# Three small jobs moved between the engines of a transformer's attention layers: a row-minimum subtraction, a length split and the issue of small DMAs

### Which function is being tuned?

```python
def _L1_attn_ref(x, wq, bq, wk, bk, wv, bv, wo, bo):
    NUM_HEADS = 16
    ...
    q2 = jnp.sum(q * q, axis=-1)
    k2 = jnp.sum(k * k, axis=-1)
    qk = jnp.einsum('bhid,bhjd->bhij', q, k)
    d2 = jnp.maximum(q2[..., :, None] + k2[..., None, :] - 2.0 * qk, 1e-12)
    attn = jax.nn.softmax(-jnp.sqrt(d2), axis=-1)
    out = jnp.einsum('bhij,bhjd->bhid', attn, v)
    ...
```

```python
    attn = jnp.einsum('bhnd,bhmd->bhnm', q, k)
    attn = jax.nn.softmax(attn, axis=-1)
    out = jnp.einsum('bhnm,bhmd->bhnd', attn, v)
```

### What was edited?

1. Layer 1: GpSimd subtracts the row minimum for all eight pairs of a batch, not four; ScalarE takes each pair's exponential in one instruction of 1024 columns, not half of the pairs in four of 256.
2. Layer 1: the second and third part of the squared lengths are made by VectorE (a cast and a subtraction, both from SBUF to SBUF) instead of GpSimd.
3. Layer 1: the two DMAs of the lengths into QS and KS are issued by ScalarE, right behind its copy of them, instead of SP; ScalarE waits for its own copy first, and that copy now also waits for the batch before's transfers and for the buffer's old scores.
4. Layers 2 and 3: the DMA of the row maxima is issued by ScalarE behind its copy instead of GpSimd, in the same manner.

```diff
--- before.py
+++ after.py
@@ -606,18 +606,11 @@
                     pool.wait_ge(rooted, 2 * b + 1)
                     nc.gpsimd.tensor_tensor(rstd[:], veps[:], mhalf[:], ALU.pow).then_inc(rooted, 1)
 
-                def send_max(b):
-                    pool.wait_ge(nm_ready, b + 1)
-                    after(pool, nm_in, 16 * b)
-                    pool.dma_start(QS[ROWS:RUN, b % NBUF, :, :], nmT[:, b % 2, :]).then_inc(nm_in, 16)
-
                 for s in range(FIRST, LAST + 4):
                     if (b := at(s, QK_AT + 3)) is not None:
                         split_qk(b)
                     if (b := at(s, H + 1)) is not None:
                         split_max(b)
-                    if (b := at(s, NM_AT + 1)) is not None:
-                        send_max(b)
                     if (b := at(s, OT_AT - 4)) is not None:
                         add_out_bias(b)
                     if (b := at(s, Y_AT + 3)) is not None:
@@ -794,8 +787,10 @@
 
                 def take_max(b):
                     act.wait_ge(nm_psum, b + 1)
-                    after(act, nm_in, 16 * (b - 1))
+                    after(act, nm_in, 16 * b)
                     nc.scalar.activation(nmT[:, b % 2, :], psA[:].rearrange("p a b -> p (a b)").bitcast(BF16)[0:PARTS * H, 0:SEQ], ACT.Copy).then_inc(nm_ready, 1)
+                    act.wait_ge(nm_ready, b + 1)
+                    act.dma_start(QS[ROWS:RUN, b % NBUF, :, :], nmT[:, b % 2, :]).then_inc(nm_in, 16)
 
                 for s in range(FIRST, LAST + 4):
                     if (b := at(s, X_AT + 1)) is not None:
@@ -885,7 +880,6 @@
     U = H // 2
     W = 2 * TB * SEQ
     BY_SCALAR = ()
-    BY_POOL = (0, 2, 4, 6)
     SLOTS = NB * H
     UNITS = NB * U
     ROOT_AT, SUB_AT, EXP_AT, TURN_AT, HALF = H, H + 1, H + U, H + U + 1, U // 2
@@ -1001,18 +995,9 @@
                         sp.dma_start(KS[rows, buf, :, :].rearrange("r h n -> r (h n)"),
                                      scratch["k"][i, a].rearrange("(c h) n -> c (h n)", h=H).unsqueeze(0).to_broadcast([PARTS, HD, H * SEQ])).then_inc(stacked[i], 16)
 
-                def lengths(b):
-                    sp.wait_ge(n2t_ready, b + 1)
-                    after(sp, n2_in, 32 * b)
-                    after(sp, scored, H * (b - NBUF + 1))
-                    sp.dma_start(QS[CROSS:CROSS + PARTS, b % NBUF, :, :], n2T[:, b % 2, 0:SEQ]).then_inc(n2_in, 16)
-                    sp.dma_start(KS[CROSS + PARTS:KR, b % NBUF, :, :], n2T[:, b % 2, SEQ:]).then_inc(n2_in, 16)
-
                 for s in range(FIRST, LAST + 8):
                     if (b := at(s, V_AT)) is not None:
                         stack(b)
-                    if (b := at(s, N2T_AT + 1)) is not None:
-                        lengths(b)
 
             @block.gpsimd
             def _(pool):
@@ -1032,12 +1017,6 @@
                     pool.wait_ge(split, 4 * b + 3)
                     nc.gpsimd.tensor_tensor(parts[:, 2, :], rest[:], parts[:, 1, :], ALU.subtract).then_inc(split, 1)
 
-                def split_rest(b):
-                    pool.wait_ge(n2_split, 4 * b + 2)
-                    nc.gpsimd.tensor_copy(n2p[:, :, 1, :], n2r[:]).then_inc(n2_split, 1)
-                    pool.wait_ge(n2_split, 4 * b + 3)
-                    nc.gpsimd.tensor_tensor(n2p[:, :, 2, :], n2r[:], n2p[:, :, 1, :], ALU.subtract).then_inc(n2_split, 1)
-
                 def take_min(u):
                     pool.wait_ge(rooted, u + 1)
                     d = D[:, u % RD, :]
@@ -1060,9 +1039,7 @@
                 for s in range(FIRST, LAST + 8):
                     if (b := at(s, QK_AT + 3)) is not None:
                         split_qk(b)
-                    if (b := at(s, N2_AT + 2)) is not None:
-                        split_rest(b)
-                    if (u := unit(s, SUB_AT)) is not None and u % U in BY_POOL:
+                    if (u := unit(s, SUB_AT)) is not None:
                         take_min(u)
                     if (b := at(s, OT_AT - 4)) is not None:
                         add_out_bias(b)
@@ -1232,23 +1209,20 @@
 
                 def take_lengths(b):
                     act.wait_ge(n2t_psum, b + 1)
-                    after(act, n2_in, 32 * (b - 1))
+                    after(act, n2_in, 32 * b)
+                    after(act, scored, H * (b - NBUF + 1))
                     nc.scalar.activation(n2T[:, b % 2, :], psA[:].rearrange("p a b -> p (a b)").bitcast(BF16)[0:PARTS * H, 0:2 * SEQ], ACT.Copy).then_inc(n2t_ready, 1)
+                    act.wait_ge(n2t_ready, b + 1)
+                    act.dma_start(QS[CROSS:CROSS + PARTS, b % NBUF, :, :], n2T[:, b % 2, 0:SEQ]).then_inc(n2_in, 16)
+                    act.dma_start(KS[CROSS + PARTS:KR, b % NBUF, :, :], n2T[:, b % 2, SEQ:]).then_inc(n2_in, 16)
 
                 def take_roots(u):
                     act.wait_ge(clamped, 2 * TB * (u + 1))
                     nc.scalar.activation(D[:, u % RD, :], D[:, u % RD, :], ACT.Sqrt).then_inc(rooted, 1)
 
                 def exps(u):
-                    if u % U in BY_POOL:
-                        act.wait_ge(less_min, len(BY_POOL) * (u // U) + BY_POOL.index(u % U) + 1)
-                        nc.scalar.activation(D[:, u % RD, 0:W], D[:, u % RD, 0:W], ACT.Exp, scale=-1.0).then_inc(expd, 1)
-                        return
-                    act.wait_ge(rooted, u + 1)
-                    for a in range(2 * TB):
-                        i = nc.scalar.activation(D[:, u % RD, a * SEQ:(a + 1) * SEQ], D[:, u % RD, a * SEQ:(a + 1) * SEQ], ACT.Exp,
-                                                 bias=D[:, u % RD, W + a:W + a + 1], scale=-1.0)
-                    i.then_inc(expd, 1)
+                    act.wait_ge(less_min, u + 1)
+                    nc.scalar.activation(D[:, u % RD, 0:W], D[:, u % RD, 0:W], ACT.Exp, scale=-1.0).then_inc(expd, 1)
 
                 def take_turned(n):
                     act.wait_ge(turned, n + 1)
@@ -1302,6 +1276,10 @@
                     nc.vector.tensor_copy(n2p[:, :, 0, :], n2).then_inc(n2_split, 1)
                     dve.wait_ge(n2_split, 4 * b + 1)
                     nc.vector.tensor_tensor(n2r[:], n2, n2p[:, :, 0, :], ALU.subtract).then_inc(n2_split, 1)
+                    dve.wait_ge(n2_split, 4 * b + 2)
+                    nc.vector.tensor_copy(n2p[:, :, 1, :], n2r[:]).then_inc(n2_split, 1)
+                    dve.wait_ge(n2_split, 4 * b + 3)
+                    nc.vector.tensor_tensor(n2p[:, :, 2, :], n2r[:], n2p[:, :, 1, :], ALU.subtract).then_inc(n2_split, 1)
 
                 def clamp(n):
                     u, j = divmod(n, 2)
```

### What does the profiler show before the change?

How to read it: one execution, slowest core, us unless ns; L and a number is a source line. 1 busy time by engine, 2 the same in 40 slices (tenths; PEclk the granted TensorE clock), 3 DMA queues, 4 the chain that set the end, 5 groups by cost and what they waited for, 6 DMA issues and landing times. The chain is left out here.

```text
span 3056.8 us, 51859 instructions
## 1 busy us (share of the span) xinstructions
PE 2358.9 (77%) x17870; PEld 1661.4 (54%) x17870; DVE 1527.2 (50%) x4247; ACT 1465.3 (48%) x3592; POOL 1186.3 (39%) x1743
## 2 busy tenths in 40 slices
PE   6999999982917989882399318999796799966861
PEld 4666666652814555542399304555453577745751
DVE  3555555542126999983133325776103466640653
ACT  4666666650525999970022113777223365622321
POOL 2444444443054555423633552332001333307245
PEclk9999999995955999995699655999898699968975
DMA  3000000002213221102111113331000333111222
GB/s 130 1 1 2 1 1 1 2 1 88 66 40 97 69 64 62 56 1 106 50 50 46 44 52 99 91 95 35 7 0 6 103 100 90 47 38 52 84 66 62
DMA packets 100670, 153.37 MB, mean 50 GB/s; under 512 B 17138, under 2 KB 70276, under 8 KB 93380
## 3 DMA queue, kind: packets, MB, share of 16 engines
q1 hardware_dynamic: 88644, 128.33, 13.6%
q0 software_dynamic: 11776, 21.81, 2.4%
HBM read 99.86 MB, written 48.24 MB: 48 GB/s over the span
## 5 line engine op out<-in xcount | busy, mean ns | idle before, releaser
L830 DVE TENSOR_REDUCE A_nmax<-A_S 128x2 f32<-128x512 f32 (+1 forms) x512 | 309.1, 621 | 228.9 <-PE A_S L658 125.1
L172 POOL TENSOR_SCALAR A_prob<-A_prob,A_rinv 128x256 f32<-128x256 f32 x512 | 235.4, 478 | 355.2 <-DVE A_rinv L388 355.2
L782 ACT ACTIVATE A_PT<-A_E 128x512 f32<-128x512 f32 (+1 forms) x512 | 275.9, 546 | 166.1 <-PE A_E L675 91.3
L383 DVE TENSOR_REDUCE A_nmax<-A_S 128x2 f32<-128x512 f32 x256 | 164.8, 685 | 154.9 <-PE A_S L259 154.9
L340 ACT ACTIVATE A_prob<-A_S,A_nmax 128x256 f32<-128x256 f32 x512 | 234.7, 477 | 4.9 <-DVE A_nmax L383 4.9
L1634 POOL DMA_INDIRECT sent<-x_state,L_row x160 | 153.9, 962 | 182.2 <-DVEq L1914 134.3
L1654 POOL DMA_INDIRECT L_rows<-results,L_row x160 | 154.8, 968 | 153.8 <-DMA results<-L_ye 108.1
L1313 DVE TENSOR_SCALAR_CACHE_REDUCE A_D<-A_S 128x256 f32<-128x256 f32 x512 | 193.4, 416 | 18.6 <-PE A_S L1121 18.1
L1134 PE MATMUL A_T<-ident_sb,A_D 128*128 128x128 f32 x1024 | 162.7, 282 | 30.7 <-DVE A_PT L1319 20.6
L1641 POOL COPY L_wr<-L_w 128x1024 f32 (+1 forms) x144 | 104.2, 725 | 202.3 <-PE L_k L1729 124.6
L1319 DVE COPY A_PT<-A_T 128x512 f32<-128x512 f32 x256 | 174.8, 685 | 8.1 <-PE A_T L1134 7.3
(11 more groups left out here) (359 smaller groups left out, 5998.8 us busy)
## 6 DMA issues: line engine op xcount, KB each, us to landing
A_QS<-stack_q SPq DMA_DIRECT2D x144, 192.0 KB
A_KS<-stack_k SPq DMA_DIRECT2D x144, 192.0 KB
L_xe<-sent SPq DMA_DIRECT2D x46, 256.0 KB, 2.9
results<-L_ye SPq DMA_DIRECT2D x46, 256.0 KB, 2.0
stack_q<-A_parts SPq DMA_DIRECT2D x48, 192.0 KB, 2.1
stack_k<-A_parts SPq DMA_DIRECT2D x48, 192.0 KB, 2.3
L_w<-f_w SPq DMA_DIRECT2D x24, 256.0 KB
sent<-A_zeros SPq DMA_DIRECT2D x9, 512.0 KB
```

Source lines behind the costliest of these rows:

```text
L172: nc.gpsimd.tensor_scalar(prob[:, n % NP, j, t, :], prob[:, n % NP, j, t, :], rinv[:, n % NP, j, t:t + 1], 1.0, ALU.mult, ALU.mult).then_i ...
L383: nc.vector.tensor_reduce(nmax[:, n % NP, j, :], psS[n % 2][j][:], AX.X, ALU.max, negate=True).then_inc(maxed, 1)
L782: nc.scalar.activation(PT[:, n % RING, :], psE[n % 2][:, 0:BLOCKS, :].rearrange("p a b -> p (a b)"), ACT.Exp, scale=scale).then_inc(expd, 1)
L830: nc.vector.tensor_reduce(nmax[:, b % 2, :, h], view, AX.X, ALU.max, negate=True).then_inc(maxed, 1)
```

### What were the times without the change?

| what | value |
|---|---|
| time, median of three (lowest to highest) | 3068.84 us (3058.93 to 3075.51) |
| profiled execution, its time / its span | 3058.93 / 3056.8 us |
| busy over the span: PE, DVE, ACT, POOL | 77%, 50%, 48%, 39% |
| layer 1 attention, 120 us of its middle (1060 to 1180 us): PE, DVE, ACT, POOL busy | 107.58, 119.35, 115.41, 60.08 us |
| layer 2 attention, 190 us of its middle (1900 to 2090 us): PE, DVE, ACT, POOL busy | 183.31, 139.68, 134.15, 72.08 us |
| layer 3 attention, 240 us of its middle (2500 to 2740 us): PE, DVE, ACT, POOL busy | 211.03, 128.57, 119.39, 60.72 us |
| granted TensorE clock in those three stretches | 1.00, 1.00, 0.90 |

### Did it help?

The kernel now needs 1.3% more time.

| | before | after |
|---|---|---|
| median of four runs each | 3072.18 us | 3107.81 us |
| lowest to highest | 3058.93 to 3076.76 us | 3105.06 to 3111.18 us |
| span of the profiled execution | 3056.8 us | 3103.4 us |
| first to last clamp of layer 1 (start to start) | 943.0 to 1327.7 = 384.7 us | 943.6 to 1378.7 = 435.1 us |
| first to last row maximum, layers 2 and 3 | 1840.2 to 2663.3 = 823.1 us | 1890.6 to 2711.9 = 821.3 us |

The ratio of after to before is 1.0132, 95% interval 1.0114 to 1.0149. In the profiled executions the span grew by 46.6 us, and all of it lies in the attention of layer 1: 50.4 us more between first and last clamp. From the first row maximum of layer 2 to the last of layer 3 the time changed by -1.8 us. The profiled execution before is the fastest of its four, so the two profiles lie further apart than the medians (35.6 us).

What follows compares the result with a forecast made beforehand. The prediction took VectorE to bound layer 1 and TensorE layers 2 and 3. Its terms summed as 3069 + 42 + 6 = 3117 us; likeliest 3115 us, range 3078 to 3145 us.

Steps and rivals of the forecast that it cites:

- VectorE sets the pace of layer 1, ScalarE's gain is worth nothing: Layer 1 attention: VectorE, busy 119.35 of 120 us, bounds; the 2.6 us a batch given back on ScalarE counts nothing.
- The new operations of VectorE are held by GpSimd for 2.4 to 2.9 us a batch with their own time: Layer 1: cast held for half a GpSimd subtraction, subtraction for a whole one; times 16 about +42 us.
- Nothing else on VectorE changes: Layer 1: only two operations of some 0.2 us and their holds were added; no change counted for writes of x_state.
- Layer 1 loses what the held operations last, and nothing for ScalarE's issues and its wait: Layer 1: about +42 us from held operations; two ScalarE DMA issues of 0.73 us and its wait counted as nothing.
- ScalarE's DMA issue in layers 2 and 3 costs 6 us: Layers 2 and 3: an issue of some 0.7 us delays exponentials TensorE needs; 0.2 us on 32 batches, +6 us.
- The sum: Whole kernel: 3069 + 42 (layer 1) + 6 (layers 2 and 3) = 3117 us.
- The strongest way to the other side: Layer 1: ScalarE really paces, VectorE is not held; up to 1.5 us a batch back, 3045 us; faster by over 0.5%: 0.08.

### Why was the prediction right, and where some of its terms were not?

The main cause of the slowdown is that VectorE's cast and subtraction of the lengths, from SBUF to SBUF, are held by GpSimd's subtractions of the row minima, which now run back to back at that place. The two took 34.6 us in 16 batches, 2.2 us a batch, where they take 0.42 us a batch when nothing holds them. With the residual between them moved to PSUM, and everything else of the change kept, they took 0.45 us a batch beside GpSimd's running subtractions, and the kernel took 3076.7 us (0.39% over the kernel before, 0.17 to 0.61%) where the whole change took 3107.8 us (1.32%, 1.14 to 1.49%). With the two operations given back to GpSimd it took 3074.7 us (0.13%, -0.07 to 0.34%). So freeing the two operations by way of PSUM gave back 31 of the 36 us between the medians, or 0.93 of the 1.32%.

Layer 1 between first and last clamp, one trace of each kernel, in us; idle is VectorE's, and the last column is TensorE's granted clock:

| kernel | stretch | VectorE busy | idle | cast and subtraction | writes of x_state | clock |
|---|---|---|---|---|---|---|
| before | 384.7 | 369.7 | 15.5 | on GpSimd | 34.3 | 0.94 |
| the whole change | 435.1 | 392.7 | 42.8 | 34.6 | 19.5 | 0.87 |
| the change, residual in PSUM | 403.6 | 368.1 | 35.9 | 7.2 | 23.0 | 0.90 |
| the change, the two operations on GpSimd | 390.2 | 364.1 | 26.5 | on GpSimd | 27.9 | 0.91 |
| the change, lengths' DMAs issued by SP | 439.9 | 417.3 | 23.0 | 43.2 | 37.3 | 0.87 |
| the change, the two operations five slots later | 421.1 | 394.6 | 26.9 | 31.4 | 28.5 | 0.87 |

- *The forecast* was 3115 us, from 3078 to 3145 us, slower with a chance of 0.80. The median is 3107.8 us, +36 us beside the runs of before, where +46 us was forecast.
- *VectorE sets the pace of layer 1, ScalarE's gain is worth nothing.* Right. VectorE was busy for 119.35 of 120 us before. With GpSimd subtracting for all pairs and nothing else changed, ScalarE was busy for 171.6 instead of 191.2 of 200 us, and the kernel took 3074.3 us beside 3071.1 us (ratio 0.9996 to 1.0030).
- *The new operations of VectorE are held by GpSimd for 2.4 to 2.9 us a batch with their own time.* The mechanism was right and the size a little high: 2.2 us was measured. The subtraction was mostly held for a whole one of GpSimd (median 1.85 us), the cast for less than half of one (median 0.66 us). In the batch of the changed kernel with the longest cast they took 1.73 and 1.85 us, each until a subtraction of GpSimd ended. The Trainium skill, page "SBUF — State Buffer", section "SBUF: two separate sides", says that VectorE and GpSimd share one pair of ports as an exclusive lock for a whole instruction, and that a VectorE operation needs it in a two-port mode or, against a GpSimd operation that reads SBUF, with two inputs in SBUF. The traces agree: 1.73 and 1.85 us with the residual in SBUF, 0.22 and 0.23 us beside the same GpSimd operations with it in PSUM.
- *Nothing else on VectorE changes.* This was left out of the sum and was wrong. The writes of x_state, held before as well (34.3 us in 32 writes), were held less after, 19.5 us, since the engines had shifted against each other. That took 14.8 us off. The shift hangs on who issues the lengths' DMAs: with them back on SP the writes took 37.3 us.
- *Layer 1 loses what the held operations last, and nothing for ScalarE's issues and its wait.* This is the step that was wrong in the mechanism. The term of layer 1 was put at 42 us as a sum of holds with their own time. By durations it is only 34.6 - 14.8 = 19.8 us, while the stretch of the clamps grew by 50.4 us in the profiled executions. 23.1 us of that is busy time of VectorE and 27.3 us is idle time, which the sum did not have. One chain is seen in the trace: while VectorE is held, TensorE stands for 2.10 us and then works for 1.60 of 3 us, and behind that the granted clock is 0.51, the lower of the two levels (1.2 GHz), for 3 us. The Trainium skill, page "TensorE: Matmul & The Clock Gate", section "What's actually happening", says that a gate passes a part of the clock's pulses by how busy TensorE has lately been; by that rule a hold on another engine comes back as slower matmuls, and the rows agree, as the clock of the layer is 0.87 in the three traces where the cast and the subtraction are held and 0.90 to 0.94 in the others of the table. But the clock does not account for the idle time: at the same 0.87 it was 42.8, 26.9 and 23.0 us. Freeing the two operations by way of PSUM took only 6.9 us of idle time away, giving them back to GpSimd 16.3 us, giving the DMA issues back to SP 19.8 us (and put 26.3 us on the held operations). The idle time belongs to how all parts lie against each other; no run here splits it further.
- *ScalarE's DMA issue in layers 2 and 3 costs 6 us.* Not seen. From the first row maximum of layer 2 to the last of layer 3 the time went from 823.1 to 821.3 us. But this stretch varies from trace to trace by more than the term: 822.2 to 833.5 us in the three traces with the issue on GpSimd, 820.8 to 843.8 us in the five with it on ScalarE. The two longest, 833.5 and 843.8 us, begin with a granted clock of 0.58 and 0.59 over their first eighth, the others with 0.72 to 0.84. A cost of a few microseconds is neither shown nor excluded.
- *The sum* came within 8 us in part by luck. The held operations took less than forecast, the writes of x_state gave 14.8 us back that was not counted, the idle time of 27.3 us was not counted either, and the 6 us of layers 2 and 3 were not seen.
- *The strongest way to the other side*, that ScalarE paced layer 1, is excluded by the run with the subtractions alone.

It takes GpSimd's full set of subtractions and VectorE's two operations together. All subtractions on GpSimd alone cost nothing that is clear of noise (above), and VectorE's two operations on top of the kernel before cost 0.32% (0.05 to 0.58%) and took 0.20 and 0.23 us, as four subtractions a batch leave their place free. ScalarE's issue of the two DMAs of the lengths is not the cause by itself: with the issue kept and the two operations back on GpSimd the kernel took 3074.7 us. With the issue given back to SP and the rest kept it took 3117.6 us (1.55%, 1.32 to 1.78%), with more hold and not less, 80.5 us against 54.2 us over the cast, the subtraction and the writes of x_state, so that run does not price the issue. Moving the cast and the subtraction five slots later gave 3097.7 us; they fell under GpSimd's next burst and were still held for most of it (31.4 us in all), so that run does not price the hold. What stays open is the last 0.39% with the residual in PSUM: the operations' own time, ScalarE's issues and TensorE's longer wait before it turns x are all in it.

### What carries over to other kernels?

Before work goes to an idle GpSimd, look for what VectorE does at that moment from SBUF to SBUF, and price it at the length of GpSimd's running instruction, not at its own. Small operations that must run beside GpSimd can keep an operand in PSUM, if a bank is free: 2.2 us a batch became 0.45 us by that. Do not take the sum of durations for the price of the stage: it was 19.8 us where the clamps lost 50.4 us, and with the DMAs issued by SP 46.2 us where they lost 55.2 us. When an edit moves one engine's work, read again which other operations are now held, or no longer.

### What did the runs show of the hardware that was not expected?

In the batch shown, a pause of TensorE of 2.10 us and 1.60 us of work in the 3 us from 1119 us on were followed by 3 us at a granted clock of 0.51. In the kernel before, VectorE was held at another place for 2.1 us a batch (2.79 us for two writes that take at least 0.335 us each), and there the clock stayed at 1.00 in the middle of the layer (1060 to 1180 us). And where the two operations lay on GpSimd, ScalarE's DMA issues at 0.73 us each cost nothing that shows in the time: with them, all eight subtractions and the split on GpSimd the kernel took 3074.7 us, with the subtractions alone 3074.3 us.
